# Routed experts on gathered pages instead of all experts for every token

**Trace summary.** One profiled execution on the slowest core, in us unless ns is written; L12 is line 12 of the kernel. 1 busy time (PEld: TensorE's weight loads), 2 busy tenths in 40 slices (PEclk: granted clock), 3 DMA queues, 4 the chain that ended last, 5 costly groups with the idle time before them and its releaser, 6 DMA issues. The chain is left out here.

```text
span 3997.4 us, 86064 instructions
## 1 busy us (share of the span) xinstructions
PE 3724.8 (93%) x28186; PEld 1678.3 (42%) x28314; DVE 3180.4 (80%) x8405; ACT 2499.8 (63%) x3000; POOL 695.3 (17%) x1459
## 2 busy tenths in 40 slices
PE   2799999999999999999999679999999999999998
PEld 1233333223233233233322246666666666666665
DVE  8678878878888888788874378888888888888887
ACT  0699989899899899899999533333333333333332
POOL 3232333233233323332331000000000000000000
PEclk7899999999999999999999889999999999999999
DMA  3333333333333333333331210000000000000000
GB/s 76 69 67 67 67 78 78 68 67 78 72 63 78 73 76 61 75 78 69 65 75 38 57 27 19 21 21 21 21 21 21 21 21 21 21 21 16 21 21 16
DMA packets 498022, 195.10 MB, mean 49 GB/s; under 512 B 412752, under 2 KB 497376, under 8 KB 497632
## 3 DMA queue, kind: packets, MB, share of 16 engines
q1 hardware_dynamic: 490544, 187.49, 20.8%
q10 hardware_dynamic: 7088, 3.02, 0.3%
HBM read 56.25 MB, written 33.55 MB: 22 GB/s over the span
## 5 line engine op out<-in xcount | busy, mean ns | idle before, releaser
L409 ACT ACTIVATE prob<-psS 128x1024 f32<-128x1024 f32 x2048 | 1950.4, 1025 | 293.8 <-PE psS L704 279.3
L716 PE MATMUL psO<-prob,v_stat 128*32 128x512 f32 x8192 | 1095.8, 607 | 3.9 <-ACT prob L409 2.5
L1010 ACT ACTIVATE sig<-psG,unscale 128x512 f32<-128x512 f32 x384 | 263.9, 687 | 1099.2 <-PE psG L1294 1099.2
L704 PE MATMUL psS<-qk 64*128 64x512 f16 x4096 | 766.3, 386 | 119.8 <-ACT prob L409 35.3
L704 PEld LDWEIGHTS psS<-qk 64*128 64x128 f16 x4096 | 195.8, 93 | 1206.8 <-ACT prob L409 992.6
L1294 PE MATMUL psG<-xT,w_f 128*128 128x512 f16 x2304 | 561.3, 380 | 18.1 <-DVE w_f L1061 17.9
L1314 PE MATMUL psD<-w_f,hid 128*128 128x256 f16 x4608 | 565.6, 273 | 7.0 <-DVE hid L1072 0.3
L1294 PE MATMUL psU<-xT,w_f 128*128 128x512 f16 x2304 | 561.2, 380 | 0.0
L1314 PEld LDWEIGHTS psD<-w_f,hid 128*128 128x128 f16 x4608 | 450.7, 98 | 128.7 <-DVE hid L1072 0.6
L1161 DVE SCALAR_TENSOR_TENSOR sig<-psG,unscale,sig 128x512 f32<-128x512 f32 x384 | 286.6, 746 | 208.5 <-ACT sig L1010 199.8
L1294 PEld LDWEIGHTS psU<-xT,w_f 128*128 128x128 f16 x2304 | 225.8, 98 | 272.8 <-issue 1.7
(11 more groups left out here) (179 smaller groups left out, 3450.0 us busy)
## 6 DMA issues: line engine op xcount, KB each, us to landing
x_tile<-in_L_attn_x SPq DMA_DIRECT2D x64, 256.0 KB, 3.1
y<-in_L_attn_x SPq DMA_DIRECT2D x16, 1024.0 KB, 6.9
x<-y SPq DMA_DIRECT2D x16, 1024.0 KB, 4.3
xb<-x SPq DMA_DIRECT2D x32, 512.0 KB, 3.8
out<-yb SPq DMA_DIRECT2D x32, 512.0 KB, 2.9
qk<-parts SPq DMA_TRANSPOSE x128, 4.5
xT<-x_parts SPq DMA_TRANSPOSE x64, 3.7
w_f<-in_L_ffn_gate_w SPq DMA_DIRECT2D x2, 512.0 KB, 13.3
```

The costliest lines, as they stand in the source:

```text
L409: nc.scalar.activation(prob[:, n % 8, :], psS[:, n % 2, :], ACT.Exp, scale=DH ** -0.5 / (QS * QS)).then_inc(exp_done, 1)
L704: mm = pe.matmul(psS[:, n % 2, 512 * e:512 * e + 512], qk[r, par, 1, pair, P * s:P * s + P], qk[r, par, 0, pair, 512 * h:512 * h + 512], s ...
L716: mm = pe.matmul(psO[32 * j:32 * j + 32, h, :], vstat[:, s, j].rearrange("p a d -> p (a d)"), prob[:, (4 * s + 2 * h + j // 2) % 8, 512 * ...
L1010: nc.scalar.activation(sig[:, c % 2, :], psG[:, c % 2, :], ACT.Sigmoid, scale=unscale[:, 0:1]).then_inc(sig_done, 1)
```

**Starting point.**

| what | value |
|---|---|
| median of three runs | 3997.7 us |
| profiled execution, own time and span | 3999.08 us, 3997.4 us |
| PE / PEld busy | 3724.8 us (93%) / 1678.3 us (42%) |
| DVE / ACT / POOL busy | 3180.4 (80%) / 2499.8 (63%) / 695.3 us (17%) |
| DMA packets, bytes | 498022, 195.10 MB |
| HBM read, written | 56.25 MB, 33.55 MB |
| mean granted TensorE clock | 0.978 |

**Computes.**

```python
x = _layernorm(x + attn(x))                       # 16 heads, softmax over 1024 keys
...
scores = sigmoid(xf @ router_w.T); sb = scores + correction_bias
grp_top = top_k(sb.reshape(S, 4, 4), 2)[0]; group_idx = top_k(grp_top.sum(-1), 2)[1]
topk_idx = top_k(where(score_mask > 0, sb, -inf), 4)[1]
w = take_along_axis(scores, topk_idx, axis=1); w = w / (w.sum(-1, keepdims=True) + 1e-20)
combine = zeros((S, 16)).at[arange(S)[:, None], topk_idx].add(w)
g = einsum('sc,ech->esh', xf, gate_w); u = einsum('sc,ech->esh', xf, up_w)    # 256 -> 64
h = silu(g) * u * combine.T[:, :, None]
routed = einsum('esh,ehc->sc', h, down_w)                                      # 64 -> 256
shared_out = silu(xf @ shared_gate_w.T) * (xf @ shared_up_w.T) @ shared_down_w.T   # 512 hidden
x = _layernorm(x + shared_out + routed)
```

**Patch.** The router moves from the expert stage into attention, two batches behind. For each batch it turns the tokens' choices into rows of pages: a page has 512 rows and belongs to one expert, and there are 16384 x 4 / 512 + 16 = 144 of them. Each batch's tokens, as high and low fp16 parts (1 KB a row), are stored once in order of tokens (xtok) and scattered four times to the page buffer xr in HBM by 32 indirect transfers of 128 rows from GpSimd; the pages are cleared ahead. Row numbers and weights go to HBM as rt, and a list holds the expert of each page. The expert stage then runs all pages: a transposing load of 512 rows, gate, up and down with that page's weights, copied by GpSimd, and a store to yr. After that come the 32 tiles with the four shared chunks alone; for each tile 16 indirect transfers gather four rows per token from yr, which VectorE adds with their weights. The last scaling of the output goes from VectorE to ScalarE.

The constants:

```diff
 E, EH, HS = 16, 64, 512
-CR, CS = E * EH // P, HS // P
-CH = CR + CS
+CS = HS // P
+TOPK = 4
+PAGE = 512
+NBLK = NTOK * TOPK // PAGE + E
+HALVES = NTOK // 512
 TAKEN = -3e38
 XS = 256.0
```

Attention on SyncE, where hg counts the head groups of a batch and `routed` holds from the third batch on:

```diff
+            def clear(first, n):
+                sp.dma_start(xr[bass.ds(first * PAGE, n * PAGE), :].rearrange("(c p) d -> p c d", p=P),
+                             zeros[:].unsqueeze(1).to_broadcast([P, n * PAGE // P, 2 * D])).then_inc(cleared, 16)
+            def route_turn(n):
+                PL_R.wait(sp, n, "lo")
+                sp.sem_inc(sp_passed, 1)
+                sp.dma_start_transpose(xrT[:].rearrange("p s t a b -> p (s t a) b"),
+                                       xr16[:].rearrange("p s t d -> p (s t d)")).then_inc(r_turned, 16)
+                sp.dma_start(token_tiles(xtok, n), xr16[:].rearrange("p s t d -> p s (t d)")).then_inc(xtok_stored, 16)
+            def route_store(n):
+                DV_R.wait(sp, n, "w4")
+                sp.dma_start(rt[bass.ds(n * 2 * P, 2 * P), :].rearrange("(h p) c -> p h c", p=P),
+                             rts[:].rearrange("p h v c -> p h (v c)")).then_inc(rt_stored, 16)
...
+                if hg == 1:
+                    load_y(b, par, edge)
...
+                if routed(edge) and hg == 0:
+                    route_turn(b - 2)
+                    if edge == "third":
+                        clear(0, E + 8)
+                    else:
+                        clear(b * 8, 8)
+                if routed(edge) and hg == 2:
+                    route_store(b - 2)
...
             def tail():
+                route_turn(B - 2)
+                clear(NBLK - 16, 8)
                 store(B - 1, 1)
+                route_store(B - 2)
+                route_turn(B - 1)
+                clear(NBLK - 8, 8)
+                route_store(B - 1)
```

Attention on GpSimd:

```diff
+            def route_split(n, par):
+                G, scaled = nc.gpsimd, c256[:].unsqueeze(2).to_broadcast([P, ST, D])
+                hi, lo = xr16[:, :, 0], xr16[:, :, 1]
+                if not (isinstance(n, int) and n == 0):
+                    pool.wait_ge(scattered, n * (16 * 32))
+                    pool.sem_inc(pool_passed, 1)
+                    pool.wait_ge(xtok_stored, n * 16)
+                    pool.sem_inc(pool_passed, 1)
+                pool.wait_ge(x1_stored, n * 16 + 32)
+                pool.sem_inc(pool_passed, 1)
+                G.tensor_tensor(ysb[:, par], ysb[:, par], scaled, ALU.mult).then_inc(r_scaled, 1)
+                pool.wait_ge(r_scaled, n + 1)
+                pool.sem_inc(pool_passed, 1)
+                G.tensor_copy(hi, ysb[:, par]).then_inc(PL_R.sem, 1)
+                PL_R.wait(pool, n, "hi")
+                G.tensor_tensor(lo, ysb[:, par], hi, ALU.subtract).then_inc(PL_R.sem, 1)
+            def scatter(n, which):
+                if 0 in which:
+                    pool.wait_ge(cleared, n * 16 + 16)
+                    pool.sem_inc(pool_passed, 1)
+                    DV_R.wait(pool, n, "pages")
+                    pool.sem_inc(pool_passed, 1)
+                for c in which:
+                    s, k = c // TOPK, c % TOPK
+                    slot = rts[:, s // SUB, 0, (s % SUB) * TOPK + k:(s % SUB) * TOPK + k + 1].bitcast(mybir.dt.uint32)
+                    nc.gpsimd.indirect_dma_start(out=xr, out_offset=bass.IndirectOffsetOnAxis(ap=slot, axis=0),
+                                                 in_=xr16[:, s].rearrange("p t d -> p (t d)"), in_offset=None).then_inc(scattered, 16)
             def stage_v(g, hg, par, s, first):
...
                     split_x(g + 5, (hg + 1) % 2)
-                if hg == 0:
+                if routed(edge) and hg == 0:
+                    if edge != "third":
+                        scatter(b - 3, range(24, 32))
+                    route_split(b - 2, par)
+                if hg == 1:
...
+                    scatter(n, range(32))
+                pool.wait_ge(scattered, 16 * 32 * B)
```

Attention on VectorE (route_choose and route_slots have some 70 small operations together, each linked to the one before by a semaphore):

```diff
+            def route_take(n):
+                PE_R.wait(dve, n, "logits")
+                step(DV_R, V.tensor_copy(ex[:].rearrange("p s e -> p (s e)"), pr[:, 0, D:D + P]))
+            def route_choose(n):
+                four = [P, ST, 4, 4]
+                pairs = sbias.rearrange("p s (g m) -> p (s g) m", m=4)
...
+                    rstep(n, None, lambda: V.match_replace(selt[:, s], best[:, s], masked[:, s], TAKEN))
+                rstep(n, f"taken{ST - 1}", lambda: V.tensor_scalar(sel16[:, 0:ST], selt, TAKEN, None, ALU.is_equal))
+                rstep(n, "sel", lambda: V.tensor_tensor(wts[:], sc, sel16[:, 0:ST], ALU.mult))
+                rstep(n, "w", lambda: V.tensor_reduce(wsum[:], wts[:], AX, ALU.add))
...
+            def route_count(n):
+                PE_R.wait(dve, n, "before")
+                ahead = pr[:, 0, D:D + P + E].rearrange("p (s e) -> p s e", e=E)
+                rstep(n, None, lambda: V.tensor_tensor(pos[:], ahead[:, 0:ST], filled[:].unsqueeze(1).to_broadcast([P, ST, E]), ALU.add))
+                rstep(n, None, lambda: V.tensor_tensor(total[:], filled[:], ahead[:, ST], ALU.add))
+            def route_slots(n):
+                every = [P, ST, E]
+                rstep(n, "total", lambda: V.tensor_scalar(fresh.bitcast(mybir.dt.int32), total[:], -1.0, None, ALU.add))
+                rstep(n, "less", lambda: V.tensor_scalar(fresh.bitcast(mybir.dt.int32), fresh.bitcast(mybir.dt.int32), 9, None, ALU.logical_shift_right))
+                rstep(n, "fresh", lambda: V.tensor_copy(added_to[:], fresh.bitcast(mybir.dt.int32)))
...
+                DV_R.wait(dve, n, "val")
+                V.memset(spare[:], 0.0)
+                for s in range(ST):
+                    rstep(n, None, lambda: V.max(best[:, s], pos[:, s]))
+                four = [P, ST, TOPK, E]
+                slot, weight = (rts[:, :, v].rearrange("p h (s k) -> p h s k", k=TOPK) for v in range(2))
...
+                    if routed(edge) and k == 0:
+                        if hg == 1:
+                            route_take(b - 2)
+                        if hg == 2:
+                            route_count(b - 2)
...
+                if routed(edge) and hg == 1:
+                    route_choose(b - 2)
+                if routed(edge) and hg == 2:
+                    route_slots(b - 2)
...
+                for n in (B - 2, B - 1):
+                    route_take(n)
+                    route_choose(n)
+                    route_count(n)
+                    route_slots(n)
```

The expert stage on SyncE:

```diff
+        def each_block(eng, one):
+            for j in range(4):
+                one(j, j % 2, "first" if j < 2 else "", None)
+            with eng.Fori(0, (NBLK - 4) // 2) as h:
+                for odd in range(2):
+                    one(h * 2 + 4 + odd, odd, "", h * 16 + 16)
...
+            def load(j, k, edge):
+                if edge == "":
+                    PE_B.wait(sp, j - 2, "up")
+                    past_wait()
+                sp.dma_start_transpose(bT[:, k], xr[bass.ds(j * PAGE, PAGE), :]).then_inc(b_loaded[k], 16)
+            def store(j, k):
+                AC_Y.wait(sp, j, "y")
+                past_wait()
+                DV_Y.wait(sp, j, "y")
+                past_wait()
+                sp.dma_start(yr[bass.ds(j * PAGE, PAGE), :].rearrange("(e t p) d -> p e t d", p=P, t=2),
+                             bout[:, k].rearrange("p e (t d) -> p e t d", t=2)).then_inc(b_stored[k], 16)
+            def one(j, k, edge, turn):
+                load(j, k, edge)
+                if edge == "":
+                    store(j - 2, k)
+            each_block(sp, one)
+            for j in (NBLK - 2, NBLK - 1):
+                store(j, j % 2)
...
+            def fetch(i, k, edge):
+                if edge == "":
+                    DV_L.wait(sp, i - 2, f"r{TOPK - 1}{SUB - 1}")
+                    past_wait()
+                sp.dma_start(rtc[:, k], rt[bass.ds(i * P, P), :]).then_inc(r_loaded[k], 16)
                 sp.dma_start(xb[:, k], rows(x1, i)).then_inc(x_loaded[k], 16)
...
-                    sp.dma_start(wg[:, half, 0:CR, :].rearrange("p c (e h) -> p (c e) h", e=2),
-                                 gw[:, P * half:P * half + P, :].rearrange("e c h -> c e h")).then_inc(loads[0], 16)
-                sp.dma_start(wd[:, 0:CR, :], dw.rearrange("(c e) h o -> (e h) c o", e=2)).then_inc(loads[2], 16)
```

The expert stage on GpSimd:

```diff
+            def one(j, k, edge, turn):
+                e = pool.value_load(listed[0:1, bass.ds(j, 1)], min_val=0, max_val=E - 1)
+                if edge == "":
+                    PE_B.wait(pool, j - 2, "up")
+                    pool.sem_inc(passed["pool"], 1)
+                G.tensor_copy(bgu[:, k].rearrange("p m q h -> p (m q) h"),
+                              wgr16[:].rearrange("p m t a h -> p (m t a) h")[:, :, bass.ds(e * EH, EH)]).then_inc(PL_B.sem, 1)
+                if edge == "":
+                    PE_Y.wait(pool, j - 2, "y")
+                    pool.sem_inc(passed["pool"], 1)
+                G.tensor_copy(bd[:, k], wdr16[:, :, bass.ds(e * D, D)]).then_inc(PL_B.sem, 1)
```

(122 more changed lines are left out.)

820 lines of the change are left out of this document (452 added, 368 removed).

**After the run.** The edit cost 35.3% of the run time.

The kernel takes 5,408.4 us (median of four runs, 5,407.2 to 5,412.7) against 3,997.3 us before (also four runs): a ratio of 1.353, 95% interval 1.351 to 1.356. That is 1,411 us slower, 888 us beyond the forecast of 4,520 us.

What follows compares the result with a forecast made beforehand. The prediction took SyncE's queue order, which keeps page loads from being prefetched, as the bound: 3,998 - 1,650 (old tiles) + 735 (tiles) + 1,200 (pages) + 100 (stalls) + 140 (behind attention) = 4,523 us; range 4,150 to 4,880 us.

Steps and rivals of the forecast that it cites:

- The page's load is not prefetched: Expert stage, pages: each transposing load waits behind a store and VectorE's eviction; about 8.3 us a page, 1,200 us.
- Attention loses 100 us: Attention: routing operations on VectorE and scatters on GpSimd added to each batch cost 100 us of stalls.
- they just fit: Attention: 32 scatters per batch on GpSimd, taken at 1.1 us each, just fit.
- the routing's small operations: Attention, VectorE: some 70 small operations add about 20 us to a batch, bunched in two of four head groups.
- A tile takes 23 us: Expert stage, shared tiles: VectorE's work with stalls takes 23 us a tile, 735 us over 32 tiles.
- VectorE's 21 us: Shared tiles: VectorE's 512-wide operations, gathered adds, residual and norm take 21 us a tile before stalls.
- 140 us behind attention: Behind attention: the last two batches are routed and scattered one after the other, 140 us more.
- The other side: Expert stage: page loads overlap, 4 us a page, 576 us together; shared stage 700 us, kernel about 3,860 us; faster 0.22.

**Why the prediction was right on the side and wrong on the size.**

**The main cause.** The kernel became 1,411 us slower mainly because transposing transfers go out late. They stand in SyncE's queue, which works in order, behind entries that wait for something else: in the pages for VectorE's eviction, in the tiles for VectorE's adds, in attention for GpSimd, which has 24 scatters to issue first. Changing the order alone in three places, two in SyncE's queue and one in GpSimd's, with the same transfers and the same arithmetic, brought the time from 5,408 to 4,412 us. Those 996 us are 71% of the loss; 721 us came from the pages, 169 us from attention, 106 us from the tiles. The other 415 us are the router's new place: attention and the stretch behind it stay 576 us longer, and the expert stage is 162 us shorter.

**The page's load is not prefetched: right, and mis-sized by 225 us.** The forecast read from the diff that the load of a page waits for the store, and so for VectorE's eviction, in the page before, and gave a page 8.3 us, 1,200 us together. It took 9.9 us, 1,425 us. The load went as forecast, 4.9 us from issue to matmul; matmuls to eviction took 4.0 instead of 3.5 us at a granted clock of 0.61, and the 0.9 to 1.2 us from the eviction's end over the store to the load's issue were left out of the sum. With nothing changed but the store, put one page later in SyncE's queue, a page took 4.9 us and the kernel 4,688 us: that shows the cause.

**Attention loses 100 us: the step that failed.** The forecast counted the work that is added to VectorE and GpSimd, found that at 1.1 us per scatter "they just fit", and took 100 us of stalls. It was 589 us. The price was nearly right (0.99 us, 1.26 us with the gap). What failed is the step from room on an engine to no harm: the 24 scatters stand ahead of GpSimd's split of x, SyncE's transposing transfer of x waits for that split, and that of q and k waits behind it; the router's own transpose waits for the other eight scatters and three passes over the rows. In one batch the exponentials stood still for 16 and 21 us over these. With the scatters divided, so that fewer stand ahead of the split, TensorE's two waits fell from 332 us, over about eleven batches, to 43 us. The time fell by only 169 us, in part because GpSimd's passes then ran beside VectorE's chain and held it up (a new wait of 125 us over twelve batches; with the passes cut in eight pieces and all three orders 39 us came back). With all three orders and no scatters at all attention still stayed 352 us longer than before. In part that is VectorE's own order: the routing's small operations, which the forecast had counted as 20 us, stand ahead of an operation that TensorE waits for, 8 us a batch. How the rest divides is open.

**A tile takes 23 us: mis-sized.** It took 28.2 us, 902 instead of 735 us. VectorE's 21 us were about right (it is busy 19.7 us of each tile); that the tile's load waits for VectorE's adds was overlooked, the same fault that the forecast had seen in the pages. With that load put ahead of the two that wait for the adds a tile took 24.7 us. GpSimd's sixteen gathers, 23 us a tile with their gaps, had no term in the sum either.

**140 us behind attention: nearly right.** It was 162 us.

**The other side.** Overlapping page loads were said to bring a page to 4 us and the kernel to about 3,860 us. With the store moved the loads did overlap in part and a page took 4.9 us, but the kernel 4,688 us, since attention and tiles had their own losses. With all three orders the expert stage is 162 us shorter than before; attention and the stretch behind it, where the router's work went, are 576 us longer.

**Why VectorE's small operations stretch.** The runs show operations of 0.23 to 0.29 us that last up to 4.2 us and end with a GpSimd pass, and in one group of them a longest one of 0.65 instead of 4.11 us once the passes are cut in eight (2.76 us in another group). The Trainium skill's page "SBUF — State Buffer", section "Who interferes with whom", says that VectorE's instructions with two inputs in SBUF, or in its two-port modes, share a port pair with GpSimd, and that the second to issue blocks for the whole of the other's instruction. The run with the scatters divided agrees: a VectorE operation of 4.16 us beside a GpSimd pass of 4.05 us.

**What to carry to other kernels.**

Work that is moved to an idle engine is not free when others wait behind it: follow each added instruction to what stands after it in its own queue, and from there through the queues that wait for that. A load is prefetched only if nothing ahead of it in its queue waits for the step that the load should overlap; read the order of waits, not the number of buffers. Before a stage is replaced, price where its work goes: here, with the three orders put right, the cheaper expert stage was worth 162 us, and the routing that made it possible cost 576 us.

**What the runs showed of the hardware.**

- An indirect transfer of 128 rows of 1 KB took GpSimd 0.99 us to scatter and 1.13 us to gather, with 0.30 us between two. One gather took 5.24 us, in a stretch in which VectorE ran a tile's sixteen adds; the median is 0.95 us.
- A transposing load of 512 rows of 1 KB occupied SyncE for 2.0 to 2.7 us and landed 4.2 to 5.0 us after its issue. With a second load issued about 3.3 us behind it and the store beside them (the store one later in the queue) it landed in 4.2 to 5.5 us, at a transfer share of 0.88.
- A GpSimd instruction over SBUF can hold a VectorE instruction until it ends: 0.29 us became 4.16 us. Before the change the same could be seen once a head group (an operation of 0.47 us at the median took 2.25 us at most, beside GpSimd's 128x1024 of 2.4 us).
